# Exponentials of 1536 columns: six score banks as two slots of three banks in an attention of 544 units

## The chip, the cores and the metric

The kernel runs on one core of a Trainium2 chip. The metric is the device time of one execution in microseconds (us), the median over several executions. Instructions of five engines appear in the trace: TensorE matmuls (PE) and their weight loads (PEld), VectorE (DVE), ScalarE (ACT), GpSimd (POOL) and SyncE (SP), which issues most of the DMAs.

## The reference, cut to what matters

A transformer layer in float32 over x of 2 x 2048 x 256: layer norm, causal attention with 16 heads of 16 channels over 4 key heads, a residual, layer norm, and a routed feed-forward net with 16 experts. The change is in the attention. Each head's 16 channels are two halves of 8, each with a softmax of its own:

```python
q1, q2 = (q[..., :half], q[..., half:])
k1, k2 = (k[..., :half], k[..., half:])
v1, v2 = (v[..., :half], v[..., half:])
scale = 1.0 / math.sqrt(half)
mask = jnp.tril(jnp.ones((seqlen, seqlen), dtype=bool))[None, None]
a1 = _causal_attn(q1, k1, v1, scale, mask)
a2 = _causal_attn(q2, k2, v2, scale, mask)
y = jnp.concatenate([a1 - lp * a2, a1 + lp * a2], axis=-1)
```

With the inputs given, a gain per head bounds the scores, so that the kernel takes its branch `bounded=True`, without the running of maxima ahead of the scores.

## The kernel before, in words

`layer` runs `project` (queries, keys and values, rotated and split into high and low parts in DRAM), `attend`, `finish` (output projection, second layer norm), `route`, `experts` and `combine`, each in a block of its own.

`attend` works through 32 steps (`STEPS`): batch b, block J of 512 queries, key head k. A step serves `REP` = 4 query heads. Within a step a unit is a tile of 128 keys of one half h against the block's queries, for all four heads, so 512 score columns a head. On the diagonal of the causal mask some units are put together from two pieces: keys of tile J*4+1 with 384 columns and of tile J*4+3 with 128, and, as each step's last unit, tile J*4+2 of both halves with 256 columns each. A step has 8J+5 units: 5, 13, 21 or 29; three of them have two pieces, and five lie on the diagonal (`diagonal`). There are 544 units in all.

A unit goes through four places. PE's `scores` (L642; matmuls at L655) multiplies keys by queries: a head's rows take 32 partitions (`TILE_ROWS`), so the four heads are four row tiles, and each head writes a PSUM bank of its own. ACT (L511) takes the exponential of two heads at once, 1024 columns (L522), from PSUM into the ring `probs`. For diagonal units DVE's `cut` (L556, L564) sets what lies above the diagonal to zero by a minimum with `cap`. PE's `values` (L668, L680) multiplies the probabilities by the values, which sums in one of two accumulator banks.

The six score banks are three slots of two banks (`S_BUFS`), and `probs` holds six pairs (`P_BUFS`). PE's order is written out by hand (`through`, L694): scores of unit t, values of unit t - 2 (`LAG`), and, two units behind a step's last values, `turn` (L686, four transposes at L690) after DVE's `copy_out` (L570). `scores` of unit t waits for the first exponential of unit t - 1: `exp_rdy >= PAIRS * t - 1`.

SP brings a step's rows of queries and keys (`load_rows`, L69: 16 DMAs at L79 and L81) into one of two sets of buffers, `rows[n % 2]`, so step n may be loaded when step n - 2 is through with its set (L492). Steps 0 and 1 are loaded in `project`. Behind all of them SP issues the load of all experts' weights into `W` (L495). `finish` begins with loads of its own on the same queue (L761), and its first matmul (L882) waits for three of them.

Semaphores: `s_rdy` counts finished pairs of scores, `exp_rdy` exponentials, `cut_rdy` cut units, `av_done` units whose values are done.

Of the kernel before, what the change touches and what calls it, by code (L numbers as in the profile page):

```python
# [22 lines left out]
ACT = mybir.ActivationFunctionType  # L23
# [5 lines left out]
P = 128  # L29
BATCH, SEQ, DIM = 2, 2048, 256  # L30
HEADS, KV_HEADS, HD = 16, 4, 16
REP = HEADS // KV_HEADS
# [3 lines left out]
BLK = 512  # L36
BT = BLK // P
# [27 lines left out]
SCALE = 1.0 / float(np.sqrt(HALF))  # L65
# [354 lines left out]
def attend(nc, w, W, V, Y, psum, q_parts, k_parts, rows, rows_in, consts, const_in, bounded_flag, flag_rdy, weights_in):  # L420

    with ExitStack() as ctx:
        def sb(name, shape, dt=F32):
            return ctx.enter_context(nc.sbuf_tensor(name, shape, dt))
# [2 lines left out]
            return ctx.enter_context(nc.semaphore(name))  # L427

        general = carve(W[:].rearrange("p e n -> p (e n)"))
        PAIRS = REP // 2  # L430
        S_BUFS, P_BUFS = 3, 6
        ACC = 2 * S_BUFS
        LAG = P_BUFS // PAIRS - 1
        TURN = LAG + 2

        def pieces_of(J):
# [8 lines left out]
        UNITS = len(units)  # L445
# [3 lines left out]
        TILE_ROWS = [slice(r * ROWS, (r + 1) * ROWS) for r in range(REP)]  # L449
        MAX_ROWS = [slice(r * ROWS, r * ROWS + PARTS) for r in range(REP)]  # L450
        MAXES = REP * BT
        C_BUFS = 2 * S_BUFS

        def chunks_of(J):
            return [(m, c) for m in range(MAXES) for c in range(J + 1)]
# [1 line left out]
        chunks_upto = [2 * sum(len(chunks_of(J)) for _, J, _ in STEPS[:n]) for n in range(len(STEPS) + 1)]  # L457

        cap, ident, lam, identb, mask = consts
        probs = sb("a_probs", [P, P_BUFS, 2, BLK])  # L460
        outT = sb("a_outT", [P, BLK])
        inv = sb("a_inv", [P, BT * REP, 2])
        normed = sb("a_normed", [P, BT * REP, 2, HALF])
# [25 lines left out]
        @block.sync  # L489
        def _(sp):  # L490
            for n in range(2, len(STEPS)):
                sp.wait_ge(s_rdy, PAIRS * first[n - 1])  # L492
                load_rows(sp, rows, q_parts, k_parts, n, rows_in)
            sp.wait_ge(s_rdy, PAIRS * UNITS)
            sp.dma_start(W[:], w["experts"].rearrange("e p n -> p e n")).then_inc(weights_in, 16)  # L495

        @block.scalar
        def _(act):
            within = is_bounded(act)

            def bring_maxima(n, h):

                act.wait_ge(mt_rdy, n * 2 + h + 1)
                nc.scalar.copy(maxT, maxt).then_inc(mt_sb, 1)
                act.wait_ge(mt_sb, n * 2 + h + 1)
                for r in range(REP):
                    for a in range(PARTS):
                        act.dma_start(mrows[h][r * ROWS + a:r * ROWS + a + 1, :].bitcast(F32),
                                      maxT[r * BT:(r + 1) * BT, a, :].bitcast(F32)).then_inc(max_in, 16)

            def all_units(bounded):  # L511
                for t, (n, pieces) in enumerate(units):
                    if t == first[n] and not bounded:
                        for h in range(2):
                            bring_maxima(n, h)
                    if t > LAG:
                        act.wait_ge(av_done, t - LAG)
                    for g in range(PAIRS):
                        u = t * PAIRS + g
                        s = u % S_BUFS  # L520
                        act.wait_ge(s_rdy, u + 1)
                        nc.scalar.activation(probs[:, u % P_BUFS], psum[:, s * 2:s * 2 + 2, :],  # L522
                                             ACT.Exp, scale=SCALE).then_inc(exp_rdy, 1)

            with act.If(within < 1):
                all_units(bounded=False)
            with act.Else():
                all_units(bounded=True)

        @block.vector  # L530
        def _(dve):
# [21 lines left out]
                nc.vector.tensor_tensor(maxpart[:, 1, :], negmax, maxpart[:, 0, :].bitcast(F32),  # L553
                                        ALU.subtract).then_inc(mp_rdy, 1)

            def cut(t):  # L556

                n, pieces = units[t]
                for g in range(PAIRS):
                    u = t * PAIRS + g  # L560
                    dve.wait_ge(exp_rdy, u + 1)
                    for h, i, lo, at in pieces:
                        square = probs[:, u % P_BUFS, :, at:at + P]
                        done = nc.vector.tensor_tensor(square, square, cap[:, None, :].to_broadcast([P, 2, P]),  # L564
                                                       ALU.min)
                done.then_inc(cut_rdy, 1)
# [29 lines left out]
            def all_units(bounded):  # L596
                for t in range(UNITS + TURN + 1):
                    if t in first[:-1] and not bounded:
                        for h in range(2):
                            find_maxima(units[t][0], h)  # L600
                    if t in diagonal:
                        cut(t)
                    if t - LAG in last:
                        copy_out(last.index(t - LAG))
                    if t - TURN - 1 in last:
                        normalise(last.index(t - TURN - 1))
# [7 lines left out]
        def _(pe):  # L614
# [27 lines left out]
            def scores(t, bounded):  # L642

                n, pieces = units[t]
                J = STEPS[n][1]
                if t:
                    pe.wait_ge(exp_rdy, PAIRS * t - 1)
                for h, i, lo, at in pieces:
                    q_rows, k_rows = rows[n % 2][h]
                    final = at == pieces[-1][3]  # L650
                    masked = i >= J * BT and not bounded
                    for head in range(REP):
                        u = t * PAIRS + head // 2
                        out = psum[:, (u % S_BUFS) * 2 + head % 2, :]
                        done = nc.tensor.matmul(out[:, at:at + BLK - lo], k_rows[TILE_ROWS[head], i * P:(i + 1) * P],  # L655
                                                q_rows[TILE_ROWS[head], lo:BLK], start=(at == 0),
                                                stop=final and bounded, skip_group_check=True)
                        if not bounded:
                            done = nc.tensor.matmul(out[:, at:at + BLK - lo], ones[MAX_ROWS[head], :],
                                                    mrows[h][MAX_ROWS[head], lo:BLK], start=False,  # L660
                                                    stop=final and not masked, skip_group_check=True)
                        if masked:
                            done = nc.tensor.matmul(out[:, at:at + P], mask[:], identb[:], start=False, stop=final,
                                                    skip_group_check=True)
                        if final and head % 2:
                            done.then_inc(s_rdy, 1)

            def values(t):  # L668

                n, pieces = units[t]  # L670
                b, J, k = STEPS[n]
                if t == first[n] and n > 1:
                    pe.wait_ge(tm_used, n - 1)
                pe.wait_ge(exp_rdy, t * PAIRS + PAIRS)
                if t in diagonal:
                    pe.wait_ge(cut_rdy, diagonal.index(t) + 1)
                for h, i, lo, at in pieces:
                    for head in range(REP):
                        u = t * PAIRS + head // 2
                        done = nc.tensor.matmul(psum[head * VC:(head + 1) * VC, ACC + n % 2, lo:BLK],  # L680
                                                V4[:, b * QT + i, k, V_AT[h]:V_AT[h] + VC],
                                                probs[:, u % P_BUFS, head % 2, at:at + BLK - lo],
                                                start=(t == first[n]), stop=(t == last[n]), skip_group_check=True)
# [10 lines left out]
            def through(t, bounded):  # L694
                if t < UNITS:
                    scores(t, bounded)
                if LAG <= t < UNITS + LAG:
                    values(t - LAG)
                if t - TURN in last:
                    turn(last.index(t - TURN))  # L700

            def all_units(bounded):
                for t in range(UNITS + TURN + 1):
                    if t in first[:-1]:
                        n = first.index(t)
                        pe.wait_ge(rows_in[n % 2], ROWS_IN * (n // 2 + 1))
                        if not bounded:
                            if n:
                                pe.wait_ge(exp_rdy, PAIRS * t)
                            for h in range(2):  # L710
                                maxima(n, h)
                    through(t, bounded)

            with pe.If(within < 1):
                all_units(bounded=False)
# [874 lines left out]
```

## Time and profile before

| what | before |
|---|---|
| median of 3 runs | 1585.23 us (1584.96 to 1587.26) |
| the profiled execution's own time | 1585.77 us |
| its span, first to last instruction | 1583.9 us |
| PE matmuls busy | 1244.9 us |
| ACT busy | 1225.3 us |
| DVE busy | 609.1 us |
| mean granted clock of TensorE | 0.937 |

The span is that of the instructions in the trace; the time of the same execution is 1.9 us longer. Busy times are sums over all stages. A granted clock of 1.00 is 2.4 GHz, of 0.50 is 1.2 GHz. In a row of the trace a group of instructions stands with its line, engine, operation, output and inputs by the program's names, and the size of one.

### The profile page before, as it was taken

The numbers are of one execution on the slowest core, as the hardware profiler recorded it, in microseconds if no ns is written. First come the engines' busy times: TensorE is split into PE (matmuls) and PEld (weight loads), VectorE is DVE, ScalarE is ACT, GpSimd is POOL, SyncE is SP. The second block draws the span as 40 slices with busy tenths as digits, with TensorE's granted clock in tenths as the row PEclk, the third lists the DMA queues.
The fourth block names the chain that finished last, engine by engine and source line by source line (L and its number), as shares of the span: only waits on it lengthen the run. The fifth ranks groups of instructions, "written<-read, shape, count | busy, mean of one in ns | idle before, by whom it ended". The sixth has DMA issues, their size and how long they took to land. (4 is left out here: it accounts for less than half of the span.)

```text
span 1583.9 us, 27285 instructions
## 1 busy us (share of the span) xinstructions
PE 1244.9 (79%) x9888; PEld 549.7 (35%) x9888; DVE 609.1 (38%) x1580; ACT 1225.3 (77%) x1476; POOL 180.3 (11%) x176
## 2 busy tenths in 40 slices
PE   4555388888888888888888888888884937999997
PEld 2333132222222222232222222222223827888654
DVE  4766273322221211155332222112112679566376
ACT  1433399999999999999999999999992610788411
POOL 3112000000000000000000000000000000555475
PEclk9977599999999999999999999999996955899999
DMA  4454342222232330023142233023007320455544
GB/s 138 136 182 146 127 128 70 65 54 54 57 75 57 67 67 2 27 77 106 59 107 54 54 67 67 19 49 67 1 13 256 106 89 1 142 159 157 113 141 143
DMA packets 78743, 138.65 MB, mean 88 GB/s; under 512 B 19888, under 2 KB 43952, under 8 KB 76464
## 3 DMA queue, kind: packets, MB, share of 16 engines
q1 hardware_dynamic: 65168, 112.91, 24.9%
q0 software_dynamic: 8064, 23.08, 5.5%
q10 hardware_dynamic: 5408, 1.26, 0.4%
q8 instruction: 68, 1.11, 0.3%
q14 instruction: 35, 0.29, 0.1%
HBM read 97.35 MB, written 39.85 MB: 87 GB/s over the span
## 5 line engine op out<-in xcount | busy, mean ns | idle before, releaser
L522 ACT ACTIVATE a_probs<-psum 128x1024 f32<-128x1024 f32 x1088 | 999.2, 1130 | 2.6 <-PE psum L655 2.4
L680 PE MATMUL psum<-a_probs,V 128*32 128x512 f32 (+3 forms) x5120 | 582.0, 540 | 2.9 <-DVE a_probs L564 2.6
L564 DVE TENSOR_TENSOR a_probs<-a_probs,a_cap 128x256 f32<-128x256 f32 x512 | 198.9, 423 | 645.0 <-ACT a_probs L522 643.4
L655 PE MATMUL psum<-q_rows,k_rows 32*128 32x512 f32 (+3 forms) x2560 | 276.8, 447 | 179.7 <-ACT a_probs L522 163.4
L655 PEld LDWEIGHTS psum<-q_rows,k_rows 32*128 32x128 f32 x2560 | 116.7, 184 | 600.1 <-ACT a_probs L522 541.7
L680 PEld LDWEIGHTS psum<-a_probs,V 128*32 128x32 f32 x5120 | 111.8, 108 | 156.5 <-issue 136.3
L773 POOL DMA_DIRECT2D xn_rows<-f_xn x8 | 6.3, 784 | 1111.5 <-DVE f_xn L860 1111.5
L1216 ACT COPY work<-W 128x770 f32 x80 | 66.7, 834 | 81.7 <-DVEq L1244 62.8
L1299 PE MATMUL psum<-e_xsT,work 128*128 128x128 f32 x640 | 89.3, 284 | 0.2 <-issue 0.2
L1206 POOL DMA_INDIRECT work<-xn_rows,token x80 | 75.4, 942 | 119.2 <-POOLq L939 64.9
L1299 PEld LDWEIGHTS psum<-e_xsT,work 128*128 128x128 f32 x640 | 79.3, 195 | 4.5 <-issue 1.8
L1378 ACT ACTIVATE c_act<-psum,W 128x512 f32<-128x512 f32 x16 | 11.0, 687 | 75.4 <-PE psum L1432 75.4
L391 PE MATMUL psum<-W 128*128 128x448 f32 x128 | 63.2, 658 | 7.4 <-DVE V L321 6.3
L1432 PE MATMUL psum<-XT,W 128*128 (+1 forms) x128 | 59.1, 608 | 3.0 <-DVEq L1387 3.0
L402 PE MATMUL psum<-W 128*128 128x128 f32 (+1 forms) x96 | 17.5, 332 | 54.7 <-DVE p_outq L342 50.3
L1264 DVE TENSOR_TENSOR work<-psum,work 128x256 f32<-128x256 f32 x80 | 34.0, 425 | 46.8 <-PE psum L1308 46.8
L1308 PE MATMUL psum<-work,e_hid 128*128 128x256 f32 x160 | 49.9, 394 | 0.8 <-DVE e_hid L1257 0.8
L391 PEld LDWEIGHTS psum<-W 128*128 128x128 f32 x128 | 30.1, 243 | 36.9 <-issue 35.1
L207 POOL TENSOR_TENSOR W<-W 128x640 f32<-128x640 f32 x16 | 26.6, 1687 | 122.7 <-DVE W L317 122.7
L570 DVE COPY a_outT<-psum 128x512 f32<-128x512 f32 x32 | 22.1, 690 | 40.7 <-PE psum L680 40.7
L1287 PE MATMUL psum<-e_ident,work 128*128 128x128 f32 x160 | 31.8, 281 | 7.4 <-DMA work<-xn_rows,token 7.4
L1366 POOL DMA_INDIRECT work<-sorted_y,slot x32 | 33.6, 1049 | 22.7 <-POOLq L1160 13.3
(144 smaller groups left out, 977.5 us busy)
## 6 DMA issues: line engine op xcount, KB each, us to landing
q_parts<-p_outq SPq DMA_DIRECT2D x64, 256.0 KB
q_rows<-q_parts SPq DMA_DIRECT2D x256, 64.0 KB, 2.5
k_rows<-k_parts SPq DMA_DIRECT2D x64, 256.0 KB, 5.0
k_rows<-k_parts SPq DMA_DIRECT2D x64, 192.0 KB, 3.7
sorted_y<-work SPq DMA_DIRECT2D x80, 128.0 KB
k_rows<-k_parts SPq DMA_DIRECT2D x64, 128.0 KB, 2.4
W<-experts SPq DMA_DIRECT2D x1, 6930.0 KB, 21.3
Y<-x SPq DMA_DIRECT2D x8, 512.0 KB, 3.8
```

What stands on the lines that cost most here:

```text
L391: last = nc.tensor.matmul(pj[:, t, 0:COLS], xnT[:, c, t * P:(t + 1) * P], wt[:, c, :], start=(c == 0), stop=(c == DC - 1))
L522: nc.scalar.activation(probs[:, u % P_BUFS], psum[:, s * 2:s * 2 + 2, :], ACT.Exp, scale=SCALE).then_inc(exp_rdy, 1)
L564: done = nc.vector.tensor_tensor(square, square, cap[:, None, :].to_broadcast([P, 2, P]), ALU.min)
L655: done = nc.tensor.matmul(out[:, at:at + BLK - lo], k_rows[TILE_ROWS[head], i * P:(i + 1) * P], q_rows[TILE_ROWS[head], lo:BLK], start=(at ...
L680: done = nc.tensor.matmul(psum[head * VC:(head + 1) * VC, ACC + n % 2, lo:BLK], V4[:, b * QT + i, k, V_AT[h]:V_AT[h] + VC], probs[:, u % P ...
L1206: nc.gpsimd.indirect_dma_start(xs[:, t % RING, :], None, xn_rows, bass.IndirectOffsetOnAxis(ap=token[:, t:t + 1], axis=0)).then_inc(x_in[t ...
L1216: nc.scalar.copy(wt[:, r, 0:EW], W[:, bass.ds(e, 1), :])
L1264: nc.vector.tensor_tensor(ys[:, r, :], psum[:, 4 + s, 0:DIM], wt[:, r, EW:EW + DIM], ALU.add).then_inc(ys_rdy, 1)
L1299: last = nc.tensor.matmul(psum[:, 2 + s, m * ET:(m + 1) * ET], wt[:, r, a:a + INTER], xsT[:, s, c, :], start=(m == 0 and c == 0), stop=(c ...
L1308: nc.tensor.matmul(psum[:, 4 + s, 0:DIM], hid[:, s, :], wt[:, r, AT_W2:AT_W2 + DIM], start=True, stop=True).then_inc(y_rdy, 1)
L1366: nc.gpsimd.indirect_dma_start(picked[n][:, t * DIM:(t + 1) * DIM], None, sorted_y, bass.IndirectOffsetOnAxis(ap=slot[:, n, t:t + 1], axis ...
L1432: last = nc.tensor.matmul(psum[:, 2 + 2 * s + m, :], W[:, EXPERTS + s, a:a + INTER], XT[:, c, bass.ds(j * BLK, BLK)], start=(c == 0), stop ...
```

## The change

The six banks become two slots of three banks. An item is a pair of unit and head, numbered `t * REP + head`, and scores run as a stream of items in groups of three (`width` 3 in the bounded branch, 2 in the other). One exponential takes a group: three banks, 1536 columns, from items that may belong to two units or two steps. `probs` becomes a ring of 12 banks. In `scores` the loop over heads is now the outer one and that over a unit's pieces the inner. `s_rdy` and `exp_rdy` count groups. Values of a unit come behind the scores of the group that lies `behind` = 2 after the one with its last item. SP's waits for a free set of rows, and for the end of the attention ahead of the load of `W`, are on `av_done` instead of `s_rdy`. The core of the diff:

```diff
-        PAIRS = REP // 2
-        S_BUFS, P_BUFS = 3, 6
-        ACC = 2 * S_BUFS
-        LAG = P_BUFS // PAIRS - 1
+        S_BANKS, P_BANKS = 6, 12
+        ACC = S_BANKS
+        LAG = 2
...
+        def width(bounded):
+
+            return 3 if bounded else 2
+
+        def group_of(t, head, bounded):
+            return (t * REP + head) // width(bounded)
...
             for n in range(2, len(STEPS)):
-                sp.wait_ge(s_rdy, PAIRS * first[n - 1])
+                sp.wait_ge(av_done, first[n - 1])
                 load_rows(sp, rows, q_parts, k_parts, n, rows_in)
-            sp.wait_ge(s_rdy, PAIRS * UNITS)
+            sp.wait_ge(av_done, UNITS)
             sp.dma_start(W[:], w["experts"].rearrange("e p n -> p e n")).then_inc(weights_in, 16)
...
+                G = width(bounded)
+                for x in range(-(-ITEMS // G)):
+                    items = range(x * G, min((x + 1) * G, ITEMS))
...
+                    if items[-1] >= P_BANKS:
+                        act.wait_ge(av_done, (items[-1] - P_BANKS) // REP + 1)
+                    at, bank = items[0] % P_BANKS, x % (S_BANKS // G) * G
+                    act.wait_ge(s_rdy, x + 1)
+                    nc.scalar.activation(probs[:, at:at + len(items), :], psum[:, bank:bank + len(items), :],
+                                         ACT.Exp, scale=SCALE).then_inc(exp_rdy, 1)
...
+                for head in range(0, REP, 2):
+                    bank = (t * REP + head) % P_BANKS
+                    dve.wait_ge(exp_rdy, group_of(t, head + 1, bounded) + 1)
...
+                if x >= slots:
+                    pe.wait_ge(exp_rdy, x - slots + 1)
+                items = range(x * G, min((x + 1) * G, ITEMS))
+                for m in items:
+                    t, head = divmod(m, REP)
...
+                    out = psum[:, x % slots * G + m - items[0], :]
+                    for h, i, lo, at in pieces:
...
-                        if final and head % 2:
-                            done.then_inc(s_rdy, 1)
+                done.then_inc(s_rdy, 1)
...
-                pe.wait_ge(exp_rdy, t * PAIRS + PAIRS)
+                pe.wait_ge(exp_rdy, group_of(t, REP - 1, bounded) + 1)
                 if t in diagonal:
                     pe.wait_ge(cut_rdy, diagonal.index(t) + 1)
...
+                behind = P_BANKS // G - 2
+                groups = -(-ITEMS // G)
+                whole = [group_of(t, REP - 1, bounded) + behind for t in range(UNITS)]
+                for x in range(groups + behind + 5):
+                    if x < groups:
+                        for m in range(x * G, min((x + 1) * G, ITEMS)):
+                            n = units[m // REP][0]
+                            if m == first[n] * REP:
+                                pe.wait_ge(rows_in[n % 2], ROWS_IN * (n // 2 + 1))
...
+                        scores(x, bounded)
+                    for t in range(UNITS):
+                        if whole[t] == x:
+                            values(t, bounded)
+                    for n in range(len(STEPS)):
+                        if whole[last[n]] + 3 == x:
+                            turn(n)
```

## Rows read from the trace of the kernel before

**Rows 1.** The page's first part: busy us, share of the span and instructions by engine.
```profile
PE 1244.9 (79%) x9888; PEld 549.7 (35%) x9888; DVE 609.1 (38%) x1580; ACT 1225.3 (77%) x1476; POOL 180.3 (11%) x176
```

**Rows 2.** Busy time in two stretches: PE, PEld, DVE, ACT, POOL, granted clock, DMA.
```profile
186.00:196.00 10.00, 7.78 (x64) 2.81 (x60) 4.75 (x12) 8.26 (x9) 0.00 (x0) 0.53 0.01 2
...
330.00:687.00 357.00, 295.34 (x2636) 79.44 (x2632) 63.90 (x167) 356.90 (x390) 0.00 (x0) 1.00 0.20 45
```

**Rows 3.** The page's costliest groups: busy us, mean ns, idle us before, releaser.
```profile
L522 ACT ACTIVATE a_probs<-psum 128x1024 f32<-128x1024 f32 x1088 | 999.2, 1130 | 2.6 <-PE psum L655 2.4
L680 PE MATMUL psum<-a_probs,V 128*32 128x512 f32 (+3 forms) x5120 | 582.0, 540 | 2.9 <-DVE a_probs L564 2.6
```

**Rows 4.** Groups of ACT by line and shape, whole span.
```profile
L237 ACT ACTIVATE W<-psum 128x1280 f32<-128x1280 f32 x8 | 9.9, 1235 | 0.0
...
L236 ACT ACTIVATE W<-psum 128x256 f32<-128x256 f32 x8 | 3.1, 386 | 14.2 <-PE psum L391 14.1
```

**Rows 5.** PE in order of time (start, us), a two-piece unit; groups by shape, 330 to 1200.
```profile
330.75 0.51 PE L655 MATMUL psum<-q_rows,k_rows 32*128 32x512 f32 x4 [0.33 <-ACT a_probs L522]
331.19 1.06 PE L680 MATMUL psum<-a_probs,V 128*32 128x512 f32 x8
...
336.25 0.51 PE L655 MATMUL psum<-q_rows,k_rows 32*128 32x384 f32 x8 [0.33 <-ACT a_probs L522]
...
L655 PE MATMUL psum<-q_rows,k_rows 32*128 32x384 f32 x192 | 21.6, 439 | 15.0 <-ACT a_probs L522 15.0
...
L655 PE MATMUL psum<-q_rows,k_rows 32*128 32x128 f32 x192 | 10.9, 217 | 0.0
```

**Rows 6.** PE and ACT in order of time in the first step, at half the granted clock.
```profile
191.95 0.80 PE L655 MATMUL psum<-q_rows,k_rows 32*128 32x384 f32 x8
192.68 1.94 PE L680 MATMUL psum<-a_probs,V 128*32 128x384 f32 x16
194.55 0.80 PE L655 MATMUL psum<-q_rows,k_rows 32*128 32x256 f32 x8
...
192.85 1.94 ACT L522 ACTIVATE a_probs<-psum 128x1024 f32<-128x1024 f32 x2 [0.71 <-PE psum L655]
```

**Rows 7.** DVE's cuts in order of time: one pair and two pairs of two pieces.
```profile
338.06 0.76 DVE L564 TENSOR_TENSOR a_probs<-a_probs,a_cap 128x256 f32<-128x256 f32 x2 [0.49 <-ACT a_probs L522]
...
699.86 1.49 DVE L564 TENSOR_TENSOR a_probs<-a_probs,a_cap 128x256 f32<-128x256 f32 x4
```

**Rows 8.** PE in order of time: the transposes of a step's output.
```profile
702.97 0.66 PE L690 MATMUL psum<-a_ident,a_outT 128*128 128x128 f32 x4
```

**Rows 9.** Row loads of step 3: SP, PEld and PE by time; issue to landing, 204.5 to 215.
```profile
204.63 0.30 SPq L79 DMA_DIRECT2D q_rows<-q_parts  x1
...
212.66 0.42 SPq L81 DMA_DIRECT2D k_rows<-k_parts  x1
...
k_rows<-k_parts SPq DMA_DIRECT2D x8, 64.0 KB, 2.1
...
205.82 0.51 PE L655 MATMUL psum<-q_rows,k_rows 32*128 32x512 f32 x4 [0.27 <-ACT a_probs L522]
...
215.00 0.18 PEld L655 LDWEIGHTS psum<-q_rows,k_rows 32*128 32x128 f32 x1 [1.14 <-DMA k_rows<-k_parts]
...
215.03 0.50 PE L655 MATMUL psum<-q_rows,k_rows 32*128 32x512 f32 x4 [0.27 <-ACT a_probs L522]
```

**Rows 10.** The attention's end in order of time: SP's load of W, last values, next stage.
```profile
1185.06 0.40 SPq L495 DMA_DIRECT2D W<-experts  x1
...
1188.12 1.07 PE L680 MATMUL psum<-a_probs,V 128*32 128x256 f32 x16 [0.76 <-DVE a_probs L564]
...
1207.66 1.94 PE L882 MATMUL psum<-f_ident,f_y 128*128 128x128 f32 x8 [17.02 <-DMA f_gw<-gate_w]
```

**Rows 11.** PE in `combine` after an idle time, and the stretch behind it with its clock.
```profile
1488.92 1.83 PE L1432 MATMUL psum<-XT,W 128*128 128x512 f32 x2 [3.00 <-DVEq L1387]
...
1489.20:1492.00 2.80, 2.80 (x4) 1.00 (x3) 0.00 (x0) 0.00 (x0) 2.00 (x3) 0.50 0.32 94
```

More of the change, by code:

```diff
@@ L451, in attend @@
         MAXES = REP * BT
-        C_BUFS = 2 * S_BUFS
+        C_BUFS = S_BANKS
+        ITEMS = UNITS * REP
+        def width(bounded):
+            return 3 if bounded else 2
+        def group_of(t, head, bounded):
+            return (t * REP + head) // width(bounded)
         def chunks_of(J):
@@ L459, in attend @@
         cap, ident, lam, identb, mask = consts
-        probs = sb("a_probs", [P, P_BUFS, 2, BLK])
+        probs = sb("a_probs", [P, P_BANKS, BLK])
         outT = sb("a_outT", [P, BLK])
@@ L511, in all_units @@
             def all_units(bounded):
-                for t, (n, pieces) in enumerate(units):
-                    if t == first[n] and not bounded:
-                        for h in range(2):
[L515 to L523, printed above, removed]
+                G = width(bounded)
+                for x in range(-(-ITEMS // G)):
+                    items = range(x * G, min((x + 1) * G, ITEMS))
+                    t = items[0] // REP
+                    if items[0] == first[units[t][0]] * REP and not bounded:
+                        for h in range(2):
+                            bring_maxima(units[t][0], h)
+                    if items[-1] >= P_BANKS:
[4 more added lines that the diff above has]
+                                         ACT.Exp, scale=SCALE).then_inc(exp_rdy, 1)
             with act.If(within < 1):
@@ L554, in find_maxima, with cut @@
                                         ALU.subtract).then_inc(mp_rdy, 1)
-            def cut(t):
+            def cut(t, bounded):
                 n, pieces = units[t]
-                for g in range(PAIRS):
-                    u = t * PAIRS + g
-                    dve.wait_ge(exp_rdy, u + 1)
+                for head in range(0, REP, 2):
+                    bank = (t * REP + head) % P_BANKS
+                    dve.wait_ge(exp_rdy, group_of(t, head + 1, bounded) + 1)
                     for h, i, lo, at in pieces:
-                        square = probs[:, u % P_BUFS, :, at:at + P]
+                        square = probs[:, bank:bank + 2, at:at + P]
                         done = nc.vector.tensor_tensor(square, square, cap[:, None, :].to_broadcast([P, 2, P]),
@@ L601, in all_units @@
                     if t in diagonal:
-                        cut(t)
+                        cut(t, bounded)
                     if t - LAG in last:
@@ L640, in maxima, with scores @@
                 pe.wait_ge(max_in, (n * 2 + h + 1) * REP * PARTS * 16)
[L642 to L654, printed above, removed]
+            def scores(x, bounded):
+                G = width(bounded)
+                slots = S_BANKS // G
+                if x >= slots:
[3 more added lines that the diff above has]
+                    t, head = divmod(m, REP)
+                    n, pieces = units[t]
+                    J = STEPS[n][1]
+                    out = psum[:, x % slots * G + m - items[0], :]
+                    for h, i, lo, at in pieces:
+                        q_rows, k_rows = rows[n % 2][h]
+                        final = at == pieces[-1][3]
+                        masked = i >= J * BT and not bounded
                         done = nc.tensor.matmul(out[:, at:at + BLK - lo], k_rows[TILE_ROWS[head], i * P:(i + 1) * P],
@@ L664, in scores, with values @@
                                                     skip_group_check=True)
-                        if final and head % 2:
-                            done.then_inc(s_rdy, 1)
-            def values(t):
+                done.then_inc(s_rdy, 1)
+            def values(t, bounded):
                 n, pieces = units[t]
@@ L678, in values @@
                     for head in range(REP):
-                        u = t * PAIRS + head // 2
                         done = nc.tensor.matmul(psum[head * VC:(head + 1) * VC, ACC + n % 2, lo:BLK],
                                                 V4[:, b * QT + i, k, V_AT[h]:V_AT[h] + VC],
-                                                probs[:, u % P_BUFS, head % 2, at:at + BLK - lo],
+                                                probs[:, (t * REP + head) % P_BANKS, at:at + BLK - lo],
                                                 start=(t == first[n]), stop=(t == last[n]), skip_group_check=True)
@@ L692, in turn @@
                 done.then_inc(tm_rdy, 1)
[L694 to L700, printed above, removed]
-            def all_units(bounded):
[L703 to L712, printed above, removed]
+            def all_units(bounded):
+                G = width(bounded)
+                behind = P_BANKS // G - 2
[7 more added lines that the diff above has]
+                                pe.wait_ge(rows_in[n % 2], ROWS_IN * (n // 2 + 1))
+                                if not bounded:
+                                    if n:
+                                        pe.wait_ge(exp_rdy, x)
+                                    for h in range(2):
+                                        maxima(n, h)
+                        scores(x, bounded)
[5 more added lines that the diff above has]
+                            turn(n)
             with pe.If(within < 1):
```

## The prediction, made before the change was built or run

> **What bounds the kernel now.** I read the engines' shares first: ScalarE (ACT) is busy for 77% of the span, TensorE (PE) for 79% [rows 1]. A share over the whole span mixes stages, so the busy time by stretches comes next. In the long middle of the attention ACT is busy 356.90 of 357 us, PE 295.34 (83%), at the full granted clock, 1.00 of 2.4 GHz [rows 2]. The groups by line say why: the exponential of L522 runs 1088 times in 999.2 us, so one of 1024 columns takes 0.918 us, and in all that time it idled 2.6 us. The values' matmuls (L680) waited only 2.6 us in all for the cut on VectorE (DVE) [rows 3]. So the attention lasts as long as its exponentials, and everything else in it is paid for only where it reaches ACT late. That cover is what the change touches.
>
> **The gain.** Items are 544 units x 4 heads = 2176; 1088 exponentials become 726. What is saved is the part of one that doesn't grow with its columns. The means of 1280 and of 256 columns are 1235 and 386 ns: 849 ns for 1024 columns, 0.829 a column [rows 4]. Of 0.918 us that leaves 0.069 fixed. One of 1536 then follows the last after 0.918 + 512 x 0.829 ns = 1.342 us; 725 of them and the last single item (0.49) make 973.4 against 999.2, so -25.5 us, or 1.836 to 1.790 us a unit. With a fixed part of 0.05 it is -18, with 0.09 -33. The row speaks for 0.069. The Trainium skill ("ScalarE: Activation LUTs", What ACT_TABLE_LOAD costs) gives 186 ns + 0.833 a column with an overlap of 93 ns back to back, a fixed part of 93 ns: it would make 946 ns of the 1024-column one, where the trace shows 918, and a gain of about 34 us.
>
> **The plain loop.** Before, three slots: scores of unit t wait for the first exponential of unit t-1. Now two: scores of group x wait for exponential x-2. Scores take 0.44 us until the values' matmuls start, values 1.06, of which about 0.06 lie under the next operation [rows 5, 6]. A group with values costs PE 1.44 us, one without 0.44; three of four have values: 4.76 against 4 x 1.342 = 5.37. PE still fits, with 0.6 to spare in three units. How late may it be? Scores start at most 0.1 after the exponential that frees the slot, take 0.51, and ACT starts 0.1 after their end (192.75 to 192.85); unhindered, two of 1024 took 1.94, so one 1.02 and one of 1536 1.45 [rows 5, 6]. That is 2.16 of 2.68 us: PE may slip 0.5 to 0.6 before ACT waits, and three values in a row slip only 0.3. So here the cost is nothing, hidden by ACT; it appears where PE gets more work or a wait.
>
> **The two-piece units.** Three units of every step (of 5, 13, 21 or 29) have two pieces. Before, the four heads' first pieces ran together on four row tiles, then the second ones: 8 matmuls in 0.51, no longer than 4 of 512 columns. The second pieces end at 336.76 and last 0.217, so they start 0.29 after the first [rows 5]. Now a head's two pieces come one behind the other on the same row tile, and the next head, in program order, starts no earlier than the second piece: 0.29 for each further head. Three such heads take 0.44 + 0.58. A shorter first piece (256 columns, the step's last unit) makes it about 0.2, an estimate from the means by columns in the same rows. The bounds are nothing, if the heads still ran together, and 0.3.
>
> **The cut.** A pair's cut of two pieces takes 0.76, two pairs 1.49 [rows 7]. Before, values stood an exponential and the scores behind the unit's last exponential. Now they come right after scores that the same exponential released: PE is there 0.1 + 0.44 later, the cut 0.1 + 0.76, or 1.6 in the third of the units whose last three heads share a group. So values that waited for nothing wait 0.3, or 1.1.
>
> Together, at a step's end (4 units, 5.33 groups, 7.15 us of ACT): values behind lengthened scores 0.44 + 0.58 + 1.0 = 2.02, and 0.44 + 0.40 + 1.0 = 1.84; the values of the two two-piece units 0.1 + 0.76 + 1.0 = 1.86 each, and 0.73 more in a third of cases, so 2.10 each; 1.33 groups without values, partly lengthened, 0.9. That is 8.96, or 1.8 too much; the lead hides 0.55, and transposing the step's output (0.66 [rows 8]), three groups later when the lead is nearly regained, takes 0.15: 1.4 us. In mid-step, around one two-piece unit, four groups take 2.02 + 1.44 + 2.10 + 0.64 = 6.2 instead of 5.37, 0.85 too much, less 0.55: 0.3. So 1.7 us for each of the 24 steps that are longer than five units: +41. Bounds: 0.6 where lead and overlap hide most (+14), 2.8 where the lead hides nothing (+67). I take 1.7, as PE has just 0.6 spare in three units.
>
> **The row loads.** SP loads step n's rows once step n-2 is through: by scores before, by values now. Where steps are five units long this has no air. Step 3's 16 issues begin at 204.63, the last is at 212.66 and lands 2.1 later: 10.1 us. Its scores start at 215.03, the weight load released by the DMA at 215.00; step 2's scores started at 205.82, so a step takes 9.21 and loading starts 1.2 before it [rows 9]. Now loading of n starts when the last values of n-2 end. They are queued on PE two groups behind: after scores that are one or two groups into step n-1. From the first scores of n-1: 2.7 (one group: 1.3) + 0.1 + 0.44, the cut's 0.3, values 1.0, the signal: 4.6, or about 3.2. So the rows land 13.3 to 14.7 after the first scores of n-1, where 9.21 was enough. PE waits ahead of the whole first group; queued behind are those scores, the values of the step before and with them the next release. ACT has two groups in hand and stops. It happens for steps 2, 3, 4 and 17 to 20, as 0, 1 and 16 load long before: 7 x (14.1 - 9.2) = +34. Bounds: 7 x 3.9 = 27 and 7 x 5.6 = 39. The two-piece costs of these steps vanish in it. The 35 units of these steps give no gain: -23.5 stays of -25.5.
>
> **The expert weights** (W) were issued at 1185.06, with the last scores; now with the last values, which ended at 1188.12 + 1.07: 4.1 later. The next stage's constants are queued behind them on the same rings: PE stood idle 17.02 us for the last of them, until 1207.66 [rows 10]. So +4; bounds 3 and 5.
>
> Fewer, larger waits of ACT and DVE, the wait for free probability banks (its values stand ahead of scores that the exponential needs anyhow) and index changes cost nothing.
>
> **The first step** runs at a granted clock of 0.53 in the mean, mostly 1.2 GHz [rows 2]: scores 0.73, values 1.87 [rows 6], so 4 x 0.73 + 3 x 1.87 = 8.5 us for three units, where four exponentials take 5.4. For the about three units until the clock rises that is +3, bounds 0 and 5.
>
> **The sum**: -23.5 + 41 + 34 + 4 + 3 = +58.5; with the profiled execution's 1585.8 that is **1644 us**. The median of the runs shown is 0.5 below that execution, so nothing changes by it. Its own range is 1620 to 1670.
>
> **Rivals.** (a) The ends are hidden: the lead soaks up cuts and pieces, as PE is only 83% busy [rows 2]. Then -23.5 + 34 + 4 and a few us: about 1604. Against it: two such units in a row overdraw the lead. (b) The clock falls in the row waits. PE would idle 3 to 5 us; after an idle of 3.00 the granted clock was 0.50, 1.2 GHz [rows 11]. At half clock a group takes 2.6 instead of 1.44, and the release comes later: 2 to 4 us in each of seven, 1644 + 20 = 1664. (c) A head's second piece overlaps nothing of its first. The Trainium skill ("TensorE: Matmul & The Clock Gate", The mechanism) lets weight loads overlap running matmuls only where the row group differs. The rows speak against it: second matmuls start 0.29 after the first [rows 5], which last 0.44, so weights came in under them. Worked out from rows, a head would cost 0.44 + 0.18 for its weight load [rows 9] instead of 0.29: 0.33 more for about eight heads in each of 25 steps, +66, 1710. (d) Faster: the fixed part of an exponential is larger than it looks. 362 fewer must bring 25.5 + 58.5 = 84 us, so it decides from 0.23 us each, and 0.3 would give 1560. For it: an instruction of 256 columns lasts 0.386, 0.17 more than its columns. Against it: 0.918 for 1024 columns leaves 0.07. (e) It does not do what it says: three banks in one instruction cost as much as three halves of two; the gain is nothing, 1644 + 23.5 = 1668.
>
> **Chances.** The forecast 0.52, (a) 0.15, (b) 0.14, (e) 0.07, (c) 0.05, (d) 0.05, near 1585 by cancelling 0.02. Over 0.2% (3 us) is what a measurement here can tell: faster 0.05, same 0.02, slower 0.93. The range leaves out (c), (d) and the thin ends: 1602 is just below (a), and 1690 is the upper bound of the step ends (+26) with (b) (+20).
>
> **What would show it.** Right: 726 exponentials at 1.34 us in plain stretches; PE waiting for the rows' DMA 3 to 5 us ahead of steps 2 to 4 and 17 to 20; ACT idle at every step's end, released by scores; L680 waiting on the cut for tens of us; the 17 us idle ahead of the next stage 4 us later against the last exponential. Wrong: ACT busy through the step ends (a), half clock inside the attention (b), an exponential well under 1.3 us (d).

## The result, and the profile after

The changed kernel took 1633.36 us (median of four runs, 1630.06 to 1636.46) against 1585.72 for the kernel before on the same chip: ratio 1.0299, 95% interval 1.027 to 1.0328, so 47.6 us slower. The profiled execution has a span of 1634.5 and a time of 1636.36; the one before has a span of 1583.9, so 50.6 are to be found.

The page of the kernel after, engines' shares and costliest groups, against [rows 1, 3]:

```profile
PE 1324.1 (81%) x9887; PEld 601.0 (37%) x9888; DVE 601.1 (37%) x1580; ACT 1214.4 (74%) x1114; POOL 180.4 (11%) x176
...
L530 ACT ACTIVATE a_probs<-psum 128x1536 f32<-128x1536 f32 x726 | 988.1, 1489 | 60.6 <-PE psum L666 59.9
L689 PE MATMUL psum<-a_probs,V 128*32 128x512 f32 (+3 forms) x5120 | 595.2, 551 | 41.3 <-DVE a_probs L572 40.3
```

The exponentials' busy time fell from 999.2 to 988.1 us and the idle time ahead of them rose from 2.6 to 60.6. Those two, -11.1 and +58.0, are 46.9; from its first to the end of its last exponential the attention grew by 47.1 (1000.8 to 1047.9). So the time is nearly all ACT waiting for scores. What the scores waited for stands in the list of waits of the kernel after (us in total, times, longest), ACT from 186 to 1236, PE from 190 to 1240:

```profile
ACT a_probs L530 <- PE psum L666: 59.9, 56, 5.2
...
PE psum L666 <- ACT a_probs L530: 68.7, 163, 0.7
PE psum L689 <- DVE a_probs L572: 40.3, 88, 1.4
PE psum L666 <- DMA k_rows<-k_parts: 26.0, 7, 4.8
```

The first PE row is the loop's own rhythm (scores wait until a slot is read). New are the other two: values waiting for the cut, 88 times, and seven waits for rows, the first scores of steps 2 to 4 and 17 to 20. Where they fall is read by stretches of the kernel after: its first exponential to the first scores of step 4, from there to step 16, to step 20, to near the end (edges to within 0.4 us), then one row wait (PE, PEld, DVE, ACT, POOL, granted clock, DMA):

```profile
186.60:241.70 55.10, 38.76 (x360) 16.64 (x360) 27.47 (x75) 36.47 (x26) 0.00 (x0) 0.81 0.23 68
241.70:709.40 467.70, 415.02 (x3508) 127.69 (x3505) 97.05 (x265) 456.05 (x336) 0.00 (x0) 0.99 0.23 54
709.40:766.30 56.90, 41.13 (x405) 18.07 (x402) 31.44 (x87) 38.52 (x28) 0.00 (x0) 0.85 0.29 84
766.30:1180.00 413.70, 367.15 (x3114) 113.45 (x3114) 87.79 (x242) 402.50 (x297) 0.00 (x0) 0.99 0.24 58
...
209.60:216.20 6.60, 5.67 (x49) 2.58 (x49) 2.89 (x9) 3.61 (x3) 0.00 (x0) 0.50 0.02 7
```

The kernel before reached the first scores of steps 4, 16 and 20 here (its PE in order of time):

```profile
224.23 0.50 PE L655 MATMUL psum<-q_rows,k_rows 32*128 32x512 f32 x4 [0.27 <-ACT a_probs L522]
...
686.90 0.51 PE L655 MATMUL psum<-q_rows,k_rows 32*128 32x512 f32 x4 [0.42 <-ACT a_probs L522]
...
723.86 0.51 PE L655 MATMUL psum<-q_rows,k_rows 32*128 32x512 f32 x4 [0.27 <-ACT a_probs L522]
```

The kernel after has them at 241.35, 709.18 and 766.24. Stretch against stretch: to step 4 54.7 us instead of 37.9 (+16.9), steps 4 to 15 467.8 instead of 462.7 (+5.2), steps 16 to 19 57.1 instead of 37.0 (+20.1), from step 20 to the last exponential's end +5.0, from there to the next stage's first matmul 23.8 instead of 20.5 (+3.3), ahead of the first exponential +0.3, behind the attention nothing. Up to rounding that is the 50.6.

A row wait in order of time, kernel after, step 3 (SP, PE and ACT):

```profile
210.53 0.80 PE L666 MATMUL psum<-q_rows,k_rows 32*128 32x256 f32 x4 [3.82 <-DMA k_rows<-k_parts]
211.26 1.93 PE L689 MATMUL psum<-a_probs,V 128*32 128x384 f32 x16
213.13 1.22 PE L666 MATMUL psum<-q_rows,k_rows 32*128 32x512 f32 x10
214.28 1.94 PE L689 MATMUL psum<-a_probs,V 128*32 128x256 f32 x16
...
216.27 0.30 SPq L79 DMA_DIRECT2D q_rows<-q_parts  x1
...
224.03 0.42 SPq L81 DMA_DIRECT2D k_rows<-k_parts  x1
...
226.00 0.50 PE L666 MATMUL psum<-q_rows,k_rows 32*128 32x512 f32 x3 [4.02 <-DMA k_rows<-k_parts]
...
226.60 1.45 ACT L530 ACTIVATE a_probs<-psum 128x1536 f32<-128x1536 f32 x1 [3.74 <-PE psum L666]
```

Step 1's last values run at 214.28 to 216.22, 3.75 us after the first scores of step 2 at 210.53; SP starts 0.05 later, issues for 8.2 us, and the rows release the scores 9.7 us after the first issue. PE stood idle 4.02 us, ACT 3.74. [rows 9] had the first issue 1.19 ahead of the first scores of the step before; here it comes 5.74 behind them. Values and scores around 211 to 216 take the times of [rows 6]: the granted clock is 0.50 of 2.4 GHz there, after the 3.82 us that PE had stood idle for step 2's rows.

A step's end in order of time, kernel after (PEld, PE and DVE; the row with x3 is what runs at 399.80, the first pieces):

```profile
398.57 1.06 PE L689 MATMUL psum<-a_probs,V 128*32 128x512 f32 x8
399.57 0.30 PEld L666 LDWEIGHTS psum<-q_rows,k_rows 32*128 32x128 f32 x6 [0.84 <-ACT a_probs L530]
399.57 0.52 PE L666 MATMUL psum<-q_rows,k_rows 32*128 32x384 f32 x6
...
399.57 0.46 PE L666 MATMUL psum<-q_rows,k_rows 32*128 32x384 f32 x3
...
403.49 0.76 DVE L572 TENSOR_TENSOR a_probs<-a_probs,a_cap 128x256 f32<-128x256 f32 x2 [0.58 <-ACT a_probs L530]
...
403.51 0.51 PE L666 MATMUL psum<-q_rows,k_rows 32*128 32x512 f32 x3 [0.23 <-ACT a_probs L530]
404.40 1.07 PE L689 MATMUL psum<-a_probs,V 128*32 128x384 f32 x16 [0.38 <-DVE a_probs L572]
```

Scores and cut start together at 403.5, as one exponential releases both; the cut ends at 404.25 and the values start at 404.40, 0.38 behind the end of the scores. The cut takes what it took in [rows 7], but in all of the kernel before values waited 2.6 us for it [rows 3]. And three heads' six two-piece matmuls take 0.52 us, about as long as eight did in [rows 5] (0.51).

The end of the attention, kernel after, in order of time:

```profile
1235.69 1.07 PE L689 MATMUL psum<-a_probs,V 128*32 128x256 f32 x16 [0.27 <-DVE a_probs L572]
...
1236.81 0.40 SPq L502 DMA_DIRECT2D W<-experts  x1
...
1258.34 0.45 PE L895 MATMUL psum<-f_ident,f_y 128*128 128x128 f32 x1 [20.11 <-DMA f_gw<-gate_w]
```

The load of W is issued behind the last values. In [rows 10] it was issued 3.06 us ahead of them.

### The profile page after: what moved, and what is told of

The parts are those of the page before. It is cut to its first block and busy times, and to the rows that moved or that the text cites. A ratio compares the mean times of both kernels' runs of the same rounds, so it can differ in the third digit from the quotient of the medians.

```text
span 1634.5 us, 27103 instructions
## 1 busy us (share of the span) xinstructions
PE 1324.1 (81%) x9887; PEld 601.0 (37%) x9888; DVE 601.1 (37%) x1580; ACT 1214.4 (74%) x1114; POOL 180.4 (11%) x176
## 5 line engine op out<-in xcount | busy, mean ns | idle before, releaser
L530 ACT ACTIVATE a_probs<-psum 128x1536 f32<-128x1536 f32 x726 | 988.1, 1489 | 60.6 <-PE psum L666 59.9
L689 PE MATMUL psum<-a_probs,V 128*32 128x512 f32 (+3 forms) x5120 | 595.2, 551 | 41.3 <-DVE a_probs L572 40.3
L666 PE MATMUL psum<-q_rows,k_rows 32*128 32x512 f32 (+3 forms) x2560 | 365.9, 453 | 111.8 <-ACT a_probs L530 69.9
L572 DVE TENSOR_TENSOR a_probs<-a_probs,a_cap 128x256 f32<-128x256 f32 x512 | 190.5, 422 | 710.8 <-ACT a_probs L530 710.4
L666 PEld LDWEIGHTS psum<-q_rows,k_rows 32*128 32x128 f32 x2560 | 158.3, 187 | 552.1 <-ACT a_probs L530 447.6
L689 PEld LDWEIGHTS psum<-a_probs,V 128*32 128x32 f32 x5120 | 120.5, 110 | 204.0 <-issue 162.5
L402 PE MATMUL psum<-W 128*128 128x128 f32 (+1 forms) x96 | 18.3, 345 | 54.7 <-DVE p_outq L342 50.2
L1445 PEld LDWEIGHTS psum<-XT,W 128*128 128x128 f32 x128 | 25.3, 199 | 29.3 <-issue 25.2
L1263 DVE COPY e_xsT<-psum 128x256 f32<-128x256 f32 x80 | 33.3, 416 | 5.8 <-PE psum L1300 5.7
## 6 DMA issues: line engine op xcount, KB each, us to landing
W<-experts SPq DMA_DIRECT2D x1, 6930.0 KB, 20.1
```

What stands on the lines that cost most here:

```text
L530: nc.scalar.activation(probs[:, at:at + len(items), :], psum[:, bank:bank + len(items), :], ACT.Exp, scale=SCALE).then_inc(exp_rdy, 1)
L1263: nc.vector.tensor_copy(xsT[:, s], psum[:, s, 0:DC * ET]).then_inc(xT_rdy, 1)
L1445: last = nc.tensor.matmul(psum[:, 2 + 2 * s + m, :], W[:, EXPERTS + s, a:a + INTER], XT[:, c, bass.ds(j * BLK, BLK)], start=(c == 0), stop ...
```

## The experiments

What an experiment saves or costs is the difference of two ratios to the kernel before, given in us of its 1586.

**The row loads.** The first experiment gives back the release by scores, the second puts the release by values into the kernel before.

```diff
 (on the kernel after)
-                sp.wait_ge(av_done, first[n - 1])
+                sp.wait_ge(s_rdy, group_of(last[n - 2], REP - 1, True) + 1)
 (on the kernel before)
-                sp.wait_ge(s_rdy, PAIRS * first[n - 1])
+                sp.wait_ge(av_done, first[n - 1])
```

> The changed kernel, but the row loads of step n are released as before, by the last scores of step n-2 (for the bounded branch). Theory A (the late release is the largest cost): the rows land before the scores that need them, the seven waits of 3 to 5 us go, and with them the falls of the clock inside the attention; from 1633 to about 1597, a saving of 32 to 40 us. Theory B (the steps of five units are held by cuts and pieces anyhow): a saving under 15 us.

> The kernel before, with one part of the change alone: row loads released by the values of step n-2 instead of its scores. Theory A: the release comes about 4.7 us later, the air was 0.2 to 0.8 us, so seven waits of about 4.2 us: 1585 to about 1615 (1610 to 1622). Theory B: the exponentials in hand cover it: under 1592.

The first took 1602.10, ratio 1.0102 [1.0085, 1.0119]: 31 us of the 47 go. The second took 1619.48, ratio 1.0204 [1.0186, 1.0221]: the release alone costs 32 us in a kernel that keeps its groups of two. Waits of the first, then of the second:

```profile
PE psum L666 <- DMA k_rows<-k_parts: 1.4, 3, 0.7
...
ACT a_probs L530 <- PE psum L666: 25.0, 40, 1.1
```

```profile
PE psum L655 <- DMA k_rows<-k_parts: 27.6, 7, 5.3
...
ACT a_probs L522 <- PE psum L655: 33.4, 19, 5.2
```

Neither width nor order of scores is needed for this loss. The 25.0 us that ACT still waits in the first belong to the step ends and, for some 6, to steps of five units, which still take 10.2 us in the mean instead of 9.2. In the first the granted clock stayed at 1.00 from 198 us to the attention's end.

**The cut.** No cut, all else as in the kernel after:

```diff
-                    if t in diagonal:
-                        cut(t, bounded)
...
-                if t in diagonal:
-                    pe.wait_ge(cut_rdy, diagonal.index(t) + 1)
```

> The changed kernel without the cut of the diagonal squares and without the wait for it (that part of the computation, the causal mask inside diagonal squares, is left out). Theory A (what the step ends cost is the values' wait for the cut): the 40 us of waits of the values for VectorE go and 25 to 32 us are saved, about 1604. Theory B (as predicted: the lengthened scores of two-piece units cost about half of the ends): 10 to 18 us saved, about 1619.

1605.85, ratio 1.0127 [1.011, 1.0144]: 27 us less. In its list of waits (ACT, PE) the row waits stay as they were and ACT waits 20.7 us less:

```profile
ACT a_probs L530 <- PE psum L664: 39.2, 23, 4.7
...
PE psum L664 <- DMA k_rows<-k_parts: 25.9, 7, 4.4
```

By first scores (from those of a step to those of the next) the 24 steps of more than five units take 23.0 us less (913.2 instead of 936.2) and the seven short ones 4.7 less.

**The order of the pieces.** Within a group first all first pieces, then all second ones, as before the change; once on the kernel after, once with the early row loads:

```diff
-                for m in items:
-                    ...
-                    for h, i, lo, at in pieces:
+                for turn_no in range(2):
+                    for m in items:
+                        ...
+                        if turn_no >= len(pieces):
+                            continue
+                        h, i, lo, at = pieces[turn_no]
```

> The changed kernel with the first pieces of a group's heads ahead of the second pieces, as before. Theory B (as predicted: head by head costs 0.2 to 0.29 us for each further head): 12 to 20 us saved, about 1617. Theory A (in the changed kernel's trace three heads with six pieces take 0.52 us, so order costs nothing): 1633 within 3 us.

> Early rows (1602.1) with the first pieces of a group's heads ahead of the second ones: the order of pieces again, in a kernel whose clock doesn't fall in the attention. Theory A (the order costs nothing, as other row tiles' matmuls start ahead of a head's second piece; the 5 us of the earlier run came from the clock and the waits): within 2 us of 1602. Theory B (order costs something at the ends): 1597 or less.

1628.42, ratio 1.0267 [1.025, 1.0285], overlapping that of the kernel after; and 1604.02, ratio 1.0105 [1.0087, 1.0123], where the early loads alone had 1.0102. In the second the clock fell once, in step 4, where PE had waited 1.44 us for the cut, and that step took 2.3 us longer than with the early loads alone; every longer step behind it agrees with theirs within 0.2 us. So the order is worth nothing there, and the trace of the second says why (PE in order of time): six such matmuls last about as long as in the kernel after.

```profile
405.61 0.50 PE L666 MATMUL psum<-q_rows,k_rows 32*128 32x384 f32 x6
```

**The clock in the row waits.** In front of the seven row waits PE runs 24 further matmuls of 512 columns on the old rows, into the free slot:

```diff
+                                if n in (2, 3, 4, 17, 18, 19, 20):
+                                    pe.wait_ge(exp_rdy, x - S_BANKS // G + 1)
+                                    for _ in range(8):
+                                        for r in range(3):
+                                            nc.tensor.matmul(...k_old..., ...q_old...)
                                 pe.wait_ge(rows_in[n % 2], ROWS_IN * (n // 2 + 1))
```

> The changed kernel, with 24 idle matmuls (eight rounds on three row tiles, some 3.4 us) into the free slot ahead of each of the seven waits for rows; results are overwritten by the scores. Theory C (the fall of the clock in the waits lengthens what follows: values and with them the next release): the granted clock stays at 1.00 there and 6 to 12 us are saved, about 1624. Theory D (the loads alone set the pace): within 3 us of 1633, or some us longer where the matmuls themselves delay the scores.

1625.12, ratio 1.0256 [1.0239, 1.0274]: 7 us less. The two stretches that hold the row waits, with their granted clock of 0.85 and 1.00 where the kernel after had 0.81 and 0.85:

```profile
186.20:239.20 53.00, 44.01 (x432) 20.21 (x432) 27.48 (x75) 36.48 (x26) 0.00 (x0) 0.85 0.23 71
...
704.70:755.90 51.20, 42.98 (x501) 21.48 (x498) 31.28 (x87) 38.09 (x28) 0.00 (x0) 1.00 0.31 94
```

The second, where the clock stayed up, is 5.7 us shorter than in the kernel after; the first, where it still fell, 2.1. So the lower clock is part of the loss, some 7 us or a little more of it, and not its cause.

**A deeper ring.** With 18 banks of probabilities values come four groups behind instead of two, so the cut has two exponentials more before its values are due. Alone, then with early row loads and an early load of W, then with half of the row loads issued by POOL:

```diff
-        S_BANKS, P_BANKS = 6, 12
+        S_BANKS, P_BANKS = 6, 18
 (from the second on)
-                sp.wait_ge(av_done, first[n - 1])
+                sp.wait_ge(s_rdy, group_of(last[n - 2], REP - 1, True) + 1)
...
-            sp.wait_ge(av_done, UNITS)
+            sp.wait_ge(s_rdy, -(-ITEMS // 3))
 (the third; SP keeps the other half)
+        @block.gpsimd
+        def _(pool):
+            for n in range(2, len(STEPS)):
+                pool.wait_ge(s_rdy, group_of(last[n - 2], REP - 1, True) + 1)
+                load_rows(pool, rows, q_parts, k_parts, n, pool_in, (1,))
...
```

> The changed kernel with a ring of 18 instead of 12 probability banks, so that values come four groups behind instead of two. Theory A (cut waits make the step ends, the release the steps of five units): the cut is done long before its values, 25 to 30 us saved at the ends; the release of the rows, tied to values, comes two groups (2.7 us) later in seven steps, 19 lost; so about 1623. Rival (the ends come from PE's load, not from the wait for the cut): only the loss, about 1650.

> The 18 banks, with rows and expert weights released by scores as before (for the bounded branch). Theory A: 27 less than the run with early rows alone at the ends, 4 less at the end of the attention: 1602 - 31 = 1571 (1566 to 1578), so faster than the kernel before by 1%. Rival (PE's load makes the ends): about 1598.

> The last one, with one half of each step's row loads issued on GpSimd's queue instead of SP's. With early rows the seven steps still took about 10.2 us from first scores to first scores, rows landing 0.05 us ahead of their scores, with 16 issues of 0.46 us in a row. Theory (the issue on one queue sets that pace): steps of five units come down to 9.0 us, 7 us saved, about 1564. Rival (landing, not issue, or GpSimd's slower issue): no gain.

Alone: 1633.87, ratio 1.0304 [1.0287, 1.0322], nothing gained. Its list of waits has no wait for the cut left, but PE waits 22 us longer for the rows, released by values that now come two groups later:

```profile
PE psum L666 <- DMA k_rows<-k_parts: 48.1, 7, 7.8
```

By first scores the seven short steps take 19.4 us more than in the kernel after, as I had priced, and the 24 longer ones 22.3 less, where I had expected 25 to 30; the two nearly cancel. With the early loads: 1574.54, ratio 0.9931 [0.9914, 0.9947], 11 us faster than the kernel before. ACT in order of time there, and its row in the list of waits:

```profile
419.59 271.27 ACT L530 ACTIVATE a_probs<-psum 128x1536 f32<-128x1536 f32 x201
```

```profile
ACT a_probs L530 <- PE psum L666: 10.0, 9, 1.9
```

201 exponentials run without a listed gap, (271.27 - 1.45) / 200 = 1.349 us each, through all step ends of that stretch. That mean still holds small delays: by their start times 190 of the 200 intervals are 1.335 us in the mean, and ten are up to 0.5 longer, as at 443.55 (1.84), where PE puts a step's transposes ahead of the scores. So both losses of the change lie in its waits, which can be taken off with the width kept. Two queues: 1572.13, ratio 0.9912 [0.9895, 0.9928]; 3 us less, intervals overlapping, so it stays open whether that is a gain in the whole; the 10 expected are not there. In the traces the seven short steps do come down, from 72.1 to 65.9 us (64.6 before), so one queue's issues had set their pace.

**The load of W** at the last scores, with the early row loads:

```diff
-            sp.wait_ge(av_done, UNITS)
+            sp.wait_ge(s_rdy, -(-ITEMS // 3))
```

> Early rows, and the expert weights issued at the last scores too. Theory: the next stage starts when its constants have come behind the weights, so the 4 us between last scores and last values come back in full: 1602 - 4 = 1598. Rival: the weights' transfer only shifts against other work: 1602.

1600.96, ratio 1.0083 [1.0065, 1.0101] against 1.0102 [1.0085, 1.0119] without it: 3 us, intervals overlapping. The place itself is clearer. From this issue to the first matmul of the next stage it takes 22.8 us, in this kernel and with the early rows alone (SP and PE in order of time, this kernel, then the other):

```profile
1198.51 0.40 SPq L502 DMA_DIRECT2D W<-experts  x1
...
1221.28 0.45 PE L895 MATMUL psum<-f_ident,f_y 128*128 128x128 f32 x1 [18.06 <-DMA f_gw<-gate_w]
```

```profile
1199.34 0.40 SPq L502 DMA_DIRECT2D W<-experts  x1
...
1222.17 0.45 PE L895 MATMUL psum<-f_ident,f_y 128*128 128x128 f32 x1 [21.42 <-DMA f_gw<-gate_w]
```

Counted from the end of the last exponential the next stage starts 3.4 us earlier (21.7 instead of 25.1).

**The width by itself.** The faster kernel above (18 banks, early rows, early W) with groups of two. Three slots of two banks, values seven groups behind instead of four, and the count that releases W follow from it:

```diff
-            return 3 if bounded else 2
+            return 2
```

> The kernel with 18 banks, early rows and early weights (1574.5), in groups of two items: exponentials of 1024 columns, three slots. It isolates the width. Theory: 1088 x 0.917 instead of 726 x 1.344 us is 23 us more where ACT is the bound, less some 5 in the steps of five units, where three slots leave scores more lead and the rows come earlier: about 1592 (1586 to 1598). Rival (the gain of the width is lost to two slots): 1575 or less.

1588.35, ratio 1.0009 [1.0, 1.0019], against 0.9931 with three: the width, with the slots that go with it, is worth 12 us, and without it the rest gives no gain. By first scores three a group make the 24 longer steps 15.8 us shorter and the seven short ones 4.9 longer. The exponentials of groups of two on the page (busy, mean ns, idle):

```profile
L530 ACT ACTIVATE a_probs<-psum 128x1024 f32<-128x1024 f32 x1087 | 998.6, 1270 | 2.3 <-PE psum L666 2.3
```

## Why the prediction was right or wrong

1633 stood in the range, 11 below the forecast, and the mechanisms that carry the loss were named. By its terms, predicted and measured in the profiled execution: gain -23.5 and -22, step ends +41 and +26, row loads +34 and +37, W +4 and +3.3, first step +3 and at most 0.5. About 6 us more fall in steps 4, 7 and 20 with a drop of the clock, which the sum did not have. Together that is +58.5 and, up to rounding, the measured 50.6. One step failed outright, the fall of the clock stood among the rivals only, and that the total lies so near is in part luck.

**The gain.** 1.342 us was predicted for an exponential of 1536 columns. The intervals that run without delay are 1.335 in the kernel with 18 banks and early loads, and 0.912 for 1024 columns before (374 of 388 in the long stretch of [rows 2], by start times). A unit takes 1.780 instead of 1.824, so 0.044 x 504 units in the longer steps = 22. A column costs 0.827 ns and the fixed part is 0.066, near the 0.069 that was read. (35 units without gain take 1.6 off 25.5, so its own term should have been -23.9.) Rival (e), no gain from the width, is out by the last experiment; (d), a fixed part of 0.23 or more, by the same numbers.

**The plain loop** cost nothing, as predicted: in the kernel after, too, 266 of the 330 intervals between 245 and 705 us are 1.335 in the mean.

**The step ends.** Steps 4 to 15 and from 20 on lost 10.2 net, so with the 22 gained there 32 were lost. With early rows alone, where the clock stayed at 1.00, they lost 3.9 net; the other 6.3 lie in steps 4, 7 and 20, in which the kernel after ran at half clock for a while. So the ends themselves cost 26, or 1.1 for each of 24 steps instead of 1.7. The step that failed is the two-piece units: "the next head, in program order, starts no earlier than the second piece: 0.29 for each further head". At 399.80 the records show the first pieces of all three heads running, though the second piece of the first head stands ahead of the other heads' first ones in the program: the first pieces start within 0.02 us of each other at 399.57, the second ones from 399.85 on. Six matmuls take 0.52 us, not 0.44 + 0.58, and putting the order back brought nothing (1.0105 against 1.0102). So this part took its lower bound, nothing. What carried the loss is the other part, values that wait for the cut: in the longer steps, the run without cuts and the deeper ring alone give back 23.0 and 22.3, and the deeper ring and early W, against early rows alone, 19.7. The rest, transposes and the lost lead, no run separates. Rival (a) needed the lead to hide the ends, and it did not. Rival (c), no overlap of a head's two pieces, would have made it worse and is refuted by the same rows: all six weight loads are done 0.30 us after 399.57, under first pieces that last 0.46. The Trainium skill ("TensorE: Matmul & The Clock Gate", The mechanism) lets weight loads overlap only where the row group differs and holds matmuls to program order at start and end; the trace agrees with neither, as these starts and loads show, and the measurement decides.

**The row loads.** 14.1 us from first scores to first scores were predicted for the seven steps, 14.5 is their mean (101.8 in all, from 64.6 before). The release came later by the values' place in PE's queue, as worked out, and the kernel before with this one edit lost 32. The size came out nearer than its working: that used full-speed durations, and rival (b) happened beside it. The prediction named half clock inside the attention as a sign of being wrong, and the traces show it: at seven places the attention ran at a granted clock of 0.50, 1.2 GHz, where PE had idled for the rows. (b) priced that at 20; keeping PE busy gave 7 back, with the clock held in only four of the seven. Without the fall the row term would be about 30, an estimate from that run, between its bound of 27 and the 34 taken.

**W** moved by 3.3 for 4: against the last exponential's end its issue came 4.4 later, and the next stage's first matmul came 21.5 us behind the issue instead of 22.6 (22.8 in the two experiments, wherever the issue stood).

**The first step** was costed against what ACT could do, 5.4 us for three units, but PE at half clock had already been the slower one before: [rows 6] show ACT waiting 0.71. From the first exponential to the end of the 24th item's it took 12.84 before and 13.36 after.

## What to carry to other kernels

When a release moves from the producer's progress to the consumer's, look up in the trace how long the released transfer has from landing to use: the rows here had no time to spare, and being late in seven places cost 37 us where 726 wider instructions gained 22. When an engine's work is moved right behind the event that also starts a third engine, on which it waits, look whether that wait reaches the engine that sets the pace: here 40 us of waits for the cut cost 27. A deeper ring hides them, but makes every release that hangs on the ring's end later, so move such releases first. A wider instruction saves its fixed part only (here 0.07 us, 362 times), so what is rearranged to make room for it has to stay under that sum.

## What the runs showed of the hardware that was not expected

- Matmuls on other row tiles did not wait for an earlier second piece: at 399.80 three first pieces run side by side, and all six are done in 0.52 us; in the other program order it is 0.50.
- The granted clock fell to 0.50 around all seven row waits, in which PE idled 2.7 to 4.8 us, inside an attention that ran at 1.00 in long stretches before [rows 2]; values in these stretches took 1.94 instead of 1.07 us. It also fell once in step 7, where PE had waited 1.44 us for a cut: 0.72 in the mean from 331 to 337 us. With other matmuls in the idle time, it stayed at 1.00 through steps 16 to 19, but not through steps 1 to 4.
- A deeper ring of probabilities, which took all waits for the cut away, left the time unchanged (1.0304 against 1.0299) until the row loads were taken off it.
